# Attention scores in 32-row tiles straight from the stacked keys, maximum and exponential heads alternating

**Profiler page.** One profiled execution on the slowest core, in us unless ns is written; L12 is line 12 of the kernel. 1 busy time (PEld: TensorE's weight loads), 2 busy tenths in 40 slices (PEclk: granted clock), 3 DMA queues, 4 the chain that ended last, 5 costly groups with the idle time before them and its releaser, 6 DMA issues. The chain is left out here.

```text
span 1823.5 us, 34269 instructions
## 1 busy us (share of the span) xinstructions
PE 1602.2 (88%) x10594; PEld 1195.0 (66%) x10656; DVE 1312.0 (72%) x2827; ACT 1053.2 (58%) x1879; POOL 428.2 (23%) x724
## 2 busy tenths in 40 slices
PE   4999999579999983999999995799999929989997
PEld 3777777357777762877787884577777616555554
DVE  5788787357777744899998985577666537778785
ACT  1767776336666653988887883466666514333331
POOL 3000000125545443122222201134434410000000
PEclk9999999879999995999999997899999869999999
DMA  2121211112122114000000001212121130000000
GB/s 59 41 57 42 55 46 41 58 35 50 47 56 51 45 33 152 7 16 9 24 24 24 18 18 55 47 39 63 41 49 49 30 111 12 18 18 18 18 12 24
DMA packets 104202, 73.44 MB, mean 40 GB/s; under 512 B 8784, under 2 KB 101392, under 8 KB 103824
## 3 DMA queue, kind: packets, MB, share of 16 engines
q1 hardware_dynamic: 98832, 61.84, 13.3%
q10 hardware_dynamic: 4400, 6.19, 1.0%
q0 software_dynamic: 848, 3.93, 0.6%
HBM read 36.28 MB, written 10.49 MB: 26 GB/s over the span
## 5 line engine op out<-in xcount | busy, mean ns | idle before, releaser
L1317 DVE TENSOR_TENSOR e_hidden_lo<-e_hidden,e_hidden_hi 128x512 fp32r<-128x512 f32 x256 | 186.5, 745 | 34.7 <-ACT e_hidden_hi L1094 28.9
L596 DVE TENSOR_REDUCE a_neg_max<-a_ps_max 128x2 f32<-128x512 f32 x256 | 169.0, 687 | 55.0 <-PE a_ps_max L399 53.3
L1089 ACT ACTIVATE e_hidden<-e_ps_h,e_b_hidden 128x512 f32<-128x512 f32 x256 | 176.1, 688 | 42.1 <-PE e_ps_h L977 37.1
L514 ACT ACTIVATE a_probs<-a_ps_exp 128x512 f32<-128x512 f32 x256 | 149.1, 598 | 69.1 <-PE a_ps_exp L386 64.8
L975 PE MATMUL e_ps_h<-e_x_hi,e_w_hi 128*128 128x512 f32 (+1 forms) x464 | 186.1, 401 | 1.4 <-ACT e_hidden L1089 1.4
L977 PE MATMUL e_ps_h<-e_x_hi,e_w_lo 128*128 128x512 f32 (+1 forms) x464 | 183.8, 396 | 0.0
L976 PE MATMUL e_ps_h<-e_x_lo,e_w_hi 128*128 128x512 f32 (+1 forms) x464 | 183.4, 395 | 0.0
L596 DVE TENSOR_REDUCE c_neg_max<-c_ps_max 128x2 f32<-128x512 f32 (+1 forms) x192 | 129.2, 688 | 65.8 <-PE c_ps_max L404 40.8
L1087 ACT ACTIVATE e_hidden<-e_ps_h 128x512 f32<-128x512 f32 (+1 forms) x104 | 62.0, 597 | 195.9 <-PE e_ps_h L977 195.8
L596 DVE TENSOR_REDUCE b_neg_max<-b_ps_max 128x2 f32<-128x512 f32 (+1 forms) x192 | 130.4, 689 | 51.6 <-PE b_ps_max L404 30.9
L514 ACT ACTIVATE c_probs<-c_ps_exp 128x384 f32<-128x384 f32 x256 | 122.2, 492 | 66.3 <-PE c_ps_exp L384 61.6
(11 more groups left out here) (273 smaller groups left out, 4103.8 us busy)
## 6 DMA issues: line engine op xcount, KB each, us to landing
k_blocks<-a_k_stack SPq DMA_DIRECT2D x64, 128.0 KB, 2.4
k_blocks<-b_k_stack SPq DMA_DIRECT2D x64, 128.0 KB, 2.4
k_blocks<-c_k_stack SPq DMA_DIRECT2D x64, 128.0 KB, 2.4
e_x_res<-after_stage SPq DMA_DIRECT2D x24, 256.0 KB, 3.5
e_x_in<-after_stage SPq DMA_DIRECT2D x16, 256.0 KB, 3.5
e_w_raw<-in_e_first ACTq DMA_DIRECT2D x7, 512.0 KB, 7.4
a_x_in<-x SPq DMA_DIRECT2D x16, 128.0 KB, 2.4
a_x_res<-x SPq DMA_DIRECT2D x16, 128.0 KB, 2.4
```

Source lines behind the costliest of these rows:

```text
L514: act.activation(m.probs[:, h % (2 * GH), 0:EW], exp_cols(h), ACT.Exp, scale=SCALE).then_inc(exp_done, 1)
L596: dve.tensor_reduce(m.neg_max[:, qt, GH * G + heads.start:GH * G + heads.stop], ps_max[:, n % 2, :].rearrange("p (h k) -> p h k", h=nh), A ...
L1089: act.activation(hidden[:, place(c), :], ps_h[:, bank(b, c), :], ACT.Gelu, bias=b_hidden[:, c:c + 1]).then_inc(activated, 1)
L1317: dve.tensor_tensor(hidden_lo[:, c % HR, :], hidden[:, c % HR, :], hidden_hi[:, c % HR, :].bitcast(F32), ALU.subtract).then_inc(rest_done, 1)
```

**Timings so far.**

- median of 3 runs: 1821.02 us
- span of the profiled execution: 1823.5 us
- busy in the span: PE 88%, PEld 66%, DVE 72%, ACT 58%, POOL 23%
- 60 to 300 us (stage a): PE 231.48, PEld 172.90, DVE 192.21, ACT 169.48 of 240.00; clock 1.00
- 380 to 600 us (stage b): PE 212.36, PEld 163.36, DVE 160.12, ACT 135.77 of 220.00; clock 0.99
- 1200 to 1420 us (stage c): PE 211.49, PEld 162.65, DVE 154.52, ACT 138.53 of 220.00; clock 1.00
- L596 reduce, mean of one: 687 ns (a), 689 (b), 688 (c)
- waits of TensorE in 60 to 300: exponential 4.8 us (12 times), query copy 3.0 (12)
- waits of TensorE in 380 to 600: key copies 3.2 us (2 times), low parts 2.0 (2), row maxima (L415) 1.4 (1), reduce 1.1 (3)

**Reference program.**

```
scores = jnp.einsum('bqhd,bkhd->bhqk', q, k) * scale
scores = jnp.where(causal, scores, -inf)        # stages b and c
probs  = softmax(scores, axis=-1)               # maximum of each row taken off first
out    = probs @ v
```

**Modification.**

`k_blocks`, its DMAs, its clearing and its semaphores go; the stacked keys get a ring of three buffers. Every score product is now of one head: weights and moving operand are the 32 partitions of that head, so it occupies one of four row tiles. In every slot the two pieces of an exponential head and the two pieces of a maximum head alternate; the maximum's head is two row tiles away from the exponential's, and its results go to another bank. The maximum takes 16 operations in every stage, one a head: in b and c there were 12, in slots 2 to 13, each 512 wide; now each has 384 columns in three blocks, a mask product follows each, and a small minimum merges two blocks before the maxima are split (in slot 15) for the transposition `turn_max` (slot 0 of the next turn in b and c, slot 1 in a).

```diff
-        self.k_stack = sb("k_stack", [P, NG, S], F32R)
+        self.k_stack = sb("k_stack", [P, RING, NG, S], F32R)
...
-    if causal:
-        max_ops = [(0, slice(0, GH), slice(0, P)), (1, slice(0, 2), slice(0, S)), (1, slice(2, 4), slice(0, S))]
-    else:
-        max_ops = [(qt, slice(2 * j, 2 * j + 2), slice(0, S)) for qt in range(NT) for j in range(2)]
-    KM = NG * len(max_ops)
-    MAX_FROM = (H - KM) // 2
...
+    def max_head(n):
+        return n // GH * GH + (n + GH // 2) % GH
...
-                    for g in range(GH):
-                        q = slice(ROWS * g, ROWS * g + ROWS)
-                        sp.dma_start(m.k_blocks[q, b.r, :, g, :].bitcast(F32), m.k_stack[q].bitcast(F32)).then_inc(blocks_loaded[b.r], 16)
...
+            def score_for_exp(b, h, kt):
+                G, g = divmod(h, GH)
+                rows = slice(ROWS * g, ROWS * g + ROWS)
+                keys = m.k_stack[rows, b.r, G, kt * P:kt * P + P]
+                q0, place = (P, slice(S, S + P)) if causal and kt == 1 else (0, slice(kt * S, kt * S + S))
+                ins = pe.matmul(ps_exp[:, h % 2, place], keys, m.q_shift[rows, b.r, G, q0:S], start=(kt == 0), stop=True, skip_group_check=True)
+                if kt == NT - 1:
+                    ins.then_inc(exp_scored, 1)
+
+            def score_for_max(b, n, part):
+                G, g = divmod(max_head(n), GH)
+                rows = slice(ROWS * g, ROWS * g + ROWS)
                 bank = ps_max[:, n % 2, :]
+                qt = 1 - part if causal else part
+                keys, at0 = (P, 0) if causal and part == 1 else (S, P if causal else part * S)
+                ins = pe.matmul(bank[:, at0:at0 + keys], m.q_stack[rows, b.r, G, qt * P:qt * P + P], m.k_stack[rows, b.r, G, 0:keys],
+                                start=(part == 0), stop=(part == 1 and not causal), skip_group_check=True)
+                if part == 1 and causal:
+                    own = bank.rearrange("p (c k) -> p c k", k=P)[:, 0:3:2, :]
+                    ins = pe.matmul(own, m.ident_bf[:], m.mask[:], start=False, stop=True, skip_group_check=True)
+                if part == 1:
+                    ins.then_inc(max_scored, 1)
+
+            def scores(b, h, of, n):
+                if b.there():
+                    free_exp(b, h)
+                if of.there():
+                    free_max(of, n)
+                for part in range(2):
+                    if b.there():
+                        score_for_exp(b, h, part)
+                    if of.there():
+                        score_for_max(of, n, part)
...
-                    if mx.there() and 0 <= s - MAX_FROM < KM:
-                        score_for_max(mx, s - MAX_FROM)
                     if s == at["turn_max"] and ex.there():
                         turn_max(ex)
-                    if s < 4 and tail.there():
-                        score_for_exp(tail, 12 + s)
-                    if s >= 4 and ex.there():
-                        score_for_exp(ex, s - 4)
+                    if s < 4:
+                        scores(tail, 12 + s, mx, s)
+                    else:
+                        scores(ex, s - 4, mx, s)
...
             def reduce(b, n):
+                h = max_head(n)
+                dve.wait_ge(max_scored, b.counted(H, n + 1))
...
+                blocks = 3 if causal else NT
+                dve.tensor_reduce(m.neg_max[:, 0:blocks, h], ps_max[:, n % 2, 0:EW].rearrange("p (c k) -> p c k", c=blocks),
+                                  AX.X, ALU.max, negate=True).then_inc(max_done, 1)
             def split_max(b):
-                dve.wait_ge(max_done, b.counted(KM, KM))
+                dve.wait_ge(max_done, b.counted(H, H))
+                if causal:
+                    dve.tensor_tensor(m.neg_max[:, 1, :], m.neg_max[:, 1, :], m.neg_max[:, 2, :], ALU.min).then_inc(max_merged, 1)
+                    dve.wait_ge(max_merged, b.counted(1, 1))
...
-                    if mx.there() and 0 <= s - MAX_FROM < KM:
-                        reduce(mx, s - MAX_FROM)
-                    if mx.there() and s == MAX_FROM + KM - 1:
+                    if mx.there():
+                        reduce(mx, s)
+                    if mx.there() and s == H - 1:
                         split_max(mx)
```

More of the change, by code:

```diff
@@ L102, with __init__ @@
 class Memory:
-    def __init__(self, nc, ctx, tag, k_blocks):
+    def __init__(self, nc, ctx, tag):
         def sb(name, shape, dt=F32):
             return ctx.enter_context(nc.sbuf_tensor(f"{tag}_{name}", shape, dt))
-        self.k_blocks = k_blocks
-        self.k_stack = sb("k_stack", [P, NG, S], F32R)
+        self.k_stack = sb("k_stack", [P, RING, NG, S], F32R)
         self.q_stack = sb("q_stack", [P, RING, NG, S], F32R)
@@ L115, in __init__ @@
         self.out_t = sb("out_t", [P, NG, S])
-        self.neg_max = sb("neg_max", [P, NT, H])
+        self.neg_max = sb("neg_max", [P, NT + 1, H])
         self.max_rows = sb("max_rows", [P, NT, H, ROWS])
@@ L146, in __init__ @@
         self.mask_f32 = sb("mask_f32", [P, P])
-        self.mask = sb("mask", [P, GH, P], BF16)
+        self.mask = sb("mask", [P, 2, P], BF16)
         self.neg_half = sb("neg_half", [P, NT])
@@ L167, with attention_stage @@
 SLOTS_FULL = {**SLOTS_NORM, "turn_max": 1, "shift": 1, "turn_x": 1, "copy_x": 1}
-def attention_stage(nc, tag, k_blocks, hd, causal, norm_in, norm_out, clear_blocks, x, y, w):
+def attention_stage(nc, tag, hd, causal, norm_in, norm_out, x, y, w):
     row_hi, row_lo = 3 * hd, 3 * hd + 1
@@ L190, in attention_stage @@
     at = SLOTS_FULL if not causal else SLOTS_NORM if norm_out else SLOTS
-    if causal:
-        max_ops = [(0, slice(0, GH), slice(0, P)), (1, slice(0, 2), slice(0, S)), (1, slice(2, 4), slice(0, S))]
-    else:
-        max_ops = [(qt, slice(2 * j, 2 * j + 2), slice(0, S)) for qt in range(NT) for j in range(2)]
-    KM = NG * len(max_ops)
-    MAX_FROM = (H - KM) // 2
-    CLEARED = 3 if clear_blocks else 2
+    CLEARED = 2
     EW = S + P if causal else 2 * S
+    def max_head(n):
+        return n // GH * GH + (n + GH // 2) % GH
     with ExitStack() as ctx:
-        m = Memory(nc, ctx, tag, k_blocks)
+        m = Memory(nc, ctx, tag)
         sem = stage_semaphores(nc, ctx, tag)
@@ L223, in attention_stage @@
         stored = [sem(f"stored{r}") for r in range(RING)]
-        blocks_loaded = [sem(f"blocks_loaded{r}") for r in range(RING)]
         xt_done, qk_done, v_done = sem("xt_done"), sem("qk_done"), sem("v_done")
@@ L238, in attention_stage @@
         stats_done, aggr_done, eps_done, y_done = sem("stats_done"), sem("aggr_done"), sem("eps_done"), sem("y_done")
-        v_cleared = sem("v_cleared")
+        v_cleared, max_merged = sem("v_cleared"), sem("max_merged")
         in_stats, in_aggr, in_eps, in_normed = sem("in_stats"), sem("in_aggr"), sem("in_eps"), sem("in_normed")
@@ L301, in _ @@
             pool.memset(m.neg_half[:], -0.5).then_inc(cleared, 1)
-            if clear_blocks:
-                pool.memset(m.k_blocks[:].bitcast(F32), 0.0).then_inc(cleared, 1)
             pool.wait_ge(cleared, CLEARED)
@@ L371, in weigh, with free_exp @@
                 ins.then_inc(weighed, 1)
-            def score_for_exp(b, h):
+            def free_exp(b, h):
                 if h == 0:
                     pe.wait_ge(shifted, b.counted(1, 1))
-                n = b.counted(H, h - 1)
-                if positive(count := n):
+                if positive(count := b.counted(H, h - 1)):
                     pe.wait_ge(exp_done, count)
[L379 to L387, removed]
@@ L389, in score_for_max, with free_max @@
-            def score_for_max(b, n):
-                G, o = divmod(n, len(max_ops))
-                qt, heads, keys = max_ops[o]
+            def free_max(b, n):
                 if n == 0:
                     pe.wait_ge(q_copied, b.counted(1, 1))
-                    pe.wait_ge(blocks_loaded[b.r], b.used(16 * GH))
-                if positive(count := b.counted(KM, n - 1)):
+                if positive(count := b.counted(H, n - 1)):
                     pe.wait_ge(max_done, count)
-                queries = m.q_stack[:, b.r, G, qt * P:qt * P + P]
-                bank = ps_max[:, n % 2, :]
[L399 to L405, removed]
+            def score_for_exp(b, h, kt):
[6 more added lines that the diff above has]
+                    ins.then_inc(exp_scored, 1)
@@ L553, in step @@
                         act.wait_ge(k_stacked, prep.counted(1, 1))
[L554 to L557, removed]
+                        if positive(count := prep.counted(H, (1 - RING) * H)):
+                            act.wait_ge(exp_scored, count)
+                        act.activation(m.k_stack[:, prep.r], ps_wide[:], ACT.Identity, bias=m.col[:, 2:3]).then_inc(k_copied, 1)
                     if s == at["copy_q"] and prep.there():
@@ L584, in _ @@
             dve.wait_ge(loaded, LOADED)
```

(24 more changed lines are left out.)

**Estimate beforehand.** The prediction took TensorE to set the pace in the three attention stages. It summed +93 us (b and c), -34 (a) and -6 (key copies' landing) to +53 us, expecting 1870 us, range 1775 to 1965.

**After the run.** Slower: a run takes 18.8% more time than it did.

The changed kernel takes 2167.96 us (median of 4 runs, 2164.53 to 2168.39) beside 1823.07 us (median of 4, 1820.7 to 1827.45): 1.1877 times as long, 95% interval 1.1853 to 1.1901. The profiled execution's span is 2166.6 us.

What follows compares the result with a forecast made beforehand.

Steps and rivals of the forecast that it cites:

- The sum: Whole kernel: +93 us in stages b and c, -34 in a, -6 from the key copies' landing, together +53 us.
- The wait for the row maxima: Turn start in b and c: last maximum moves from slot 13 to 15, so TensorE waits some 1.3 us.
- the small merge of two blocks: Within the wait before the maxima's transposition in b and c: merging takes about 0.2 us.
- The slots of b and c: All 16 slots take 0.63 us with the mask product between row tiles: 10.1 us a batch instead of 8.5.
- Stage a: Slots fall from 0.55 to 0.25 us; less 2.7 us for shape changes, 2.1 us a batch gained, 34 in 16.
- The other side: Attention stages: near-free tile changes gain 1.9 us a batch in b and c, about 2.5 in a; about 1720 us; faster: 0.28.

**Why the prediction was wrong.**

The prediction said 1870 us (1775 to 1965); it was 2168. The direction and the mechanism of the smaller part were right, the larger part was not foreseen. (Each attention stage, a, b and c, runs in turns of 16 slots, a turn for each batch; in a slot TensorE computes scores of one head for the row maximum and of another for the exponential. At the start of a turn the row maxima are transposed on TensorE.)

**The main cause: the granted clock.** The sum priced every TensorE operation at the full clock of the kernel before. That is the step that failed. With the change, the clock in the middle of the three attention stages fell to 0.84, 0.75 and 0.75, where it had been 1.00. It takes two things together: score products that use 32 of the 128 rows, and idle waits of 1.4 to 1.8 us at the start of each turn. Take either away and the clock there is back, or nearly. With the wait in b and c filled by eight products that nobody reads, their clock was 1.00 and the kernel took 2014.86 us; with the last maxima moved two slots ahead, so that TensorE idled there 0.8 us a turn in c and not at all in b, their clock was again 1.00 (2000.18 us); with the waits left and the products at full height (which sums four heads) it was 1.00, 0.96 and 1.00 in a, b and c (1918.35 us), and at 64 rows in between (0.94, 0.85, 0.95). Filling the turn's start in a, b and c gave 0.99, 1.00 and 1.00, and 1972.63 us. So some 195 us of the 345 went with the idling alone (2168 - 1973), although the steps that TensorE had waited for were still there. Another 22 us are the clock's as well: between stages a and b, where TensorE was busy for 37 of 70 us before the change, it was 0.76 before the change, 0.52 after it and 0.50 with all waits filled, and with products at full height 0.75, and there the stretch took 70 us again instead of 89 to 92. What is left, about 130 us, is mainly what the turns cost at full clock: 109 us over 45 turns with the fillers, 86 reckoned from the single turns that ran at full clock without them. So with the clock back in the middle of the stages the kernel still lies just above the range (1972.63 against 1965): the terms below were off too.

The Trainium skill, page "TensorE: Matmul & The Clock Gate", section "What's actually happening", says that a hardware block gates the array's clock by how busy TensorE has been recently, between two levels. The traces agree on the levels: windows of 5 us read 1.00 or 0.50, or a mixture of both (0.64). In the windows from 635 to 645 us TensorE was busy 5.00 of 5.00 us, and the clock stayed at half.

**The wait for the row maxima.** It was foreseen, as 1.3 us a turn, from the last reduce moving to the last slot, right before the transposition. It came at every turn of b and c, 1.8 us on average in b and 1.4 in c (28.5 and 22.8 us in 16 turns). The difference is the small merge of two blocks of 16 columns, estimated at 0.2 us: it took 0.20 on average in c and 0.58 in b, where it ran beside GpSimd's masking in 15 of 16 turns and ended with it. In c, 0.8 us of a wait for the query copy had stood at the same place before, so only some 0.6 us a turn were new. What was missed is the wait's second effect, on the clock, which was several times its length: filling it in b and c saved 153 us, where the waits themselves sum to 51.

**The slots of b and c.** The estimate of 0.63 us, with 0.15 us for each change of tile shape, was near, in part by luck: 0.58 us from slot to slot, where the two changes took less than estimated and the pieces in row tiles more. The same products at full height, one after the other, took 0.53; with nothing lost, overlap would have brought that to 0.30 (256, 128 and 256 columns at 0.12, 0.06 and 0.12 us). The mask product starts 0.15 us after the 128-column pieces and the next row tile 0.21 us after the mask's start, about 0.09 too late each. The other 0.10 us lie between the two pairs of pieces, which use the same two row tiles: the second pair starts 0.22 us after the first, and its weight loads 0.11 us after the first pair's start, while at full height the next weights were loaded during the product ahead. The Trainium skill, page "TensorEngine Tiling (Array Packing)", section "Key Properties", says that a change of tiling mode drains TensorE; the 0.15 and 0.21 us fit that. At full clock a turn of b grew by 3.5 us and one of c by 1.8; the forecast was 2.9 for both.

**Stage a.** A gain of 2.1 us a turn was forecast, from slots of 0.25 us instead of 0.55, less 0.30 for each pair of changes of shape. A slot took 0.43, with the change at its end. The overlap is there (both heads start within 0.01 us), but here too the second pair follows the first after 0.22 us, where 256 columns at full height take 0.12: an estimated 1.5 us over the slots of a turn. And since maximum and exponential are now issued together, each waits for the other's bank: TensorE waited 21.7 us for exponentials (up to 1.8 at a turn's start) and 13.2 for reduces, where it had been 7.8 and 2.5, about 1.5 us a turn more. At full clock a turn of a is 0.4 us longer than before, not 2.1 shorter; at the clock it got, 4.4 us longer.

**The other side.** The prediction's faster case (about 1720 us) assumed that a change between row tiles and full tiles costs next to nothing. It cost about 0.18 us in each slot of b, and the weight loads within the row tiles another 0.10.

**What to carry to other kernels.**

Price a change of TensorE's work at the clock that the changed work will be granted, not at that of the profile at hand: narrow products plus an idle gap per turn left half the clock for about half of the time in the causal stages, and that cost more than all direct costs together (at least 215 of 345 us). When products overlap in row tiles, count the full-size products that stand between them and the weights that follow one another in one tile: in b two changes of shape and one late weight load gave back 0.28 us a slot, where overlap could win 0.23 (0.58 us against 0.53 without overlap). And after moving the last of a set of operations next to its consumer, look for the wait on the engine that sets the pace: 1.8 us there were worth more than 4 us a turn (26.6 to 21.8 in b when it was filled).

**What the runs showed of the hardware that was not expected.**

- TensorE's granted clock went with the rows in use as well as with the idle time: at equal order, waits and widths it was 0.75 in b with 32 rows, 0.85 with 64 and 0.96 with 128.
- Eight products of 512 columns whose result is thrown away, put in place of a wait of 1.4 to 1.8 us a turn, made the kernel 153 us faster.
- The same wait, at the same length (1.81 us), left the clock full after one turn of b (that of 611.78 us) and halved it after the next, so that equal turns differ by 5.5 us. What decides between them is not shown.
- The VectorE minimum of two blocks of 128 x 16 elements took 0.17 or 0.18 us, but 0.56 to 0.65 whenever it overlapped GpSimd's select of 0.64 us, and then ended 0.01 to 0.03 us after the select: 16 of 32 in the changed kernel. With the maxima two slots earlier the long ones moved from b to c with the overlap.
- A row tile's next weights were loaded 0.11 us after its product's start, and its next product followed after 0.22 us. Where two slots of a stood side by side, with no other product between them, their eight pieces in four tiles all started within 0.24 us (213.51 to 213.75), the time that one slot's four take (0.22).
